# Head mixing: value products of an older unit interleaved with score products of a newer one

## What was changed

`scores` and `values` become `score` and `value`, which give one product each, and `scores_and_values(t, o)` issues the scores of unit t and the values of unit o = t - 2 in one mixed order, in the same step. Number and shapes of the products stay as they are. In PSUM only the first narrow product of a sequence starts its bank; the three score passes of c=1 go on around those of c=0. `c_done` is given once for each sequence, behind its last wide score product, and the wait for the free score buffer stands behind the first value product.

```diff
@@ -633,48 +633,72 @@
                                             kt == 0, kt == KT - 1)
                     last.then_inc(p_done, 1)
 
-            def scores(t):
-                pe.wait_ge(bl_done, 2 * t + 2)
-                for s in range(2):
-                    at_least(pe, ml_done, 2 * (t - 1) + s + 1)
-                    for c in range(CPS):
-                        own = slice(s * SEQ + c * P, s * SEQ + (c + 1) * P)
-                        seen = slice(s * SEQ + c * P, (s + 1) * SEQ)
-                        hi, lo = bc[t % 2][:, 0, :, :], bc[t % 2][:, 1, :, :]
-                        last = three_passes(pe, ps_c[:, s, c * SEQ:c * SEQ + SEQ - c * P], hi[:, 0, own], lo[:, 0, own],
-                                            hi[:, 1, seen], lo[:, 1, seen], True, True)
-                    last.then_inc(c_done, 1)
-
-            def values(t):
+            def score(t, s, c, m):
+                own = slice(s * SEQ + c * P, s * SEQ + (c + 1) * P)
+                seen = slice(s * SEQ + c * P, (s + 1) * SEQ)
+                keys, queries = ((0, 0), (0, 1), (1, 0))[m]
+                return pe.matmul(ps_c[:, s, c * SEQ:c * SEQ + SEQ - c * P], bc[t % 2][:, keys, 0, own],
+                                 bc[t % 2][:, queries, 1, seen], start=c == 1 and m == 0,
+                                 stop=c == 0 and m == 2, skip_group_check=True)
+            def value(t, s, c, low):
                 i, g, q, j = place(t)
                 o = i % 2
-
-                if j == 0:
+                seen = slice(s * SEQ + c * P, (s + 1) * SEQ)
+                mine = slice(c * SEQ, c * SEQ + SEQ - c * P)
+                if low:
+                    return pe.matmul(ps_y[0:GCH, seen], vp[o][:, s * CPS + c, j, 0, :], m_l[t % 2][:, s, mine],
+                                     start=False, stop=(j == GH - 1 and s == 1 and c == CPS - 1),
+                                     skip_group_check=True)
+                return pe.matmul(ps_y[:, seen], vp[o][:, s * CPS + c, j, :, :].rearrange("p h q -> p (h q)"),
+                                 m_h[t % 2][:, s, mine], start=(j == 0 and s == 0 and c == 0), stop=False,
+                                 skip_group_check=True)
+            def scores_and_values(t, o):
+                i, g, q, j = place(o) if o is not None else (0, 0, 0, 0)
+                if o is not None and j == 0:
                     pe.wait_ge(vp_done, i + 1)
                     at_least(pe, y_evac, i)
                 for s in range(2):
+                    if o is not None:
+                        value(o, s, 0, False)
+                    if s == 0:
+                        pe.wait_ge(bl_done, 2 * t + 2)
+                    at_least(pe, ml_done, 2 * (t - 1) + s + 1)
+                    score(t, s, 1, 0)
+                    if o is not None:
+                        value(o, s, 0, True)
+                    score(t, s, 1, 1)
+                    if o is not None:
+                        value(o, s, 1, False)
+                        done = value(o, s, 1, True)
+                        if s == 1:
+                            done.then_inc(pv_done, 1)
+                    score(t, s, 0, 0)
+                    score(t, s, 1, 2)
+                    score(t, s, 0, 1)
+                    score(t, s, 0, 2).then_inc(c_done, 1)
+            def values(t):
+                i, g, q, j = place(t)
+                pe.wait_ge(ml_done, 2 * (t + 1))
+                for s in range(2):
                     for c in range(CPS):
-                        seen = slice(s * SEQ + c * P, (s + 1) * SEQ)
-                        mine = slice(c * SEQ, c * SEQ + SEQ - c * P)
-                        pe.matmul(ps_y[:, seen], vp[o][:, s * CPS + c, j, :, :].rearrange("p h q -> p (h q)"),
-                                  m_h[t % 2][:, s, mine], start=(j == 0 and s == 0 and c == 0), stop=False,
-                                  skip_group_check=True)
-                        last = pe.matmul(ps_y[0:GCH, seen], vp[o][:, s * CPS + c, j, 0, :], m_l[t % 2][:, s, mine],
-                                         start=False, stop=(j == GH - 1 and s == 1 and c == CPS - 1),
-                                         skip_group_check=True)
+                        value(t, s, c, False)
+                        last = value(t, s, c, True)
                 last.then_inc(pv_done, 1)
 
             for t in range(UNITS + 3):
                 if t < UNITS:
                     project(t)
-                if t == UNITS + 1:
-                    pe.wait_ge(ml_done, 2 * (UNITS - 1))
-                if t == UNITS + 2:
-                    pe.wait_ge(ml_done, 2 * UNITS)
-                if t >= 3:
+                if 1 <= t <= UNITS:
+                    scores_and_values(t - 1, t - 3 if t >= 3 else None)
+                if t > UNITS:
                     values(t - 3)
-                if 1 <= t <= UNITS:
-                    scores(t - 1)
 
         @block.scalar
         def _(act):
```

## The computation

```python
def chunk(h, inp):
    val_c, B_c, C_c, ld_c = inp
    cum = jnp.cumsum(ld_c, axis=1)
    cumh = cum.transpose(0, 2, 1)
    diff = jnp.where(mask, cumh[:, :, :, None] - cumh[:, :, None, :], -jnp.inf)
    CB = jnp.einsum('blhn,bmhn->bhlm', C_c, B_c)
    M = CB * jnp.exp(diff)
    val_ch = val_c.transpose(0, 2, 1, 3)
    Y = M @ val_ch + jnp.einsum('blhn,bhdn,blh->bhld', C_c, h, jnp.exp(cum)) + Dh * val_ch
    ...
```

## Where the time went without the edit

| | before |
|---|---|
| median of 3 runs | 2098.65 us (2098.51 to 2100.74) |
| profiled execution | 2096.27 us, its span 2094.5 us |
| TensorE busy in the span | 1936.9 us (92%), 11814 products |
| VectorE, ScalarE, GpSimd busy | 1504.5 us (72%), 1080.5 us (52%), 1213.4 us (58%) |
| stretch 900 to 1000 us (head mixing): TensorE, VectorE, ScalarE, GpSimd busy | 100.00, 79.76, 60.37, 64.67 us |
| granted TensorE clock in that stretch | 1.00 |
| head mixing on TensorE: first and last value product start | 213.1 us, 1462.4 us |

### Profiler output for the unedited kernel

One profiled execution on the slowest core, in us unless ns is written; L12 is line 12 of the kernel. 1 busy time (PEld: TensorE's weight loads), 2 busy tenths in 40 slices (PEclk: granted clock), 3 DMA queues, 4 the chain that ended last, 5 costly groups with the idle time before them and its releaser, 6 DMA issues. The chain is left out here.

```text
span 2094.5 us, 33996 instructions
## 1 busy us (share of the span) xinstructions
PE 1936.9 (92%) x11814; PEld 1719.2 (82%) x11814; DVE 1504.5 (72%) x2468; ACT 1080.5 (52%) x1881; POOL 1213.4 (58%) x1730
## 2 busy tenths in 40 slices
PE   3774999999999999999999999999886799999997
PEld 3763998998999999989999999898784688888886
DVE  6994777777777778778778778777457456666663
ACT  3664556556556566556556556555434233333332
POOL 2553666666666666666666666664434455555553
PEclk9886999999999999999999999999997899999998
DMA  3336433423434424334334434430746321112200
GB/s 103 129 122 170 94 64 86 104 63 77 100 65 79 99 63 82 97 63 83 94 66 84 93 67 84 72 68 16 194 138 231 107 61 61 51 56 60 55 21 21
DMA packets 137989, 180.25 MB, mean 86 GB/s; under 512 B 43216, under 2 KB 83312, under 8 KB 137840
## 3 DMA queue, kind: packets, MB, share of 16 engines
q1 hardware_dynamic: 137840, 178.34, 34.4%
HBM read 135.54 MB, written 42.76 MB: 85 GB/s over the span
## 5 line engine op out<-in xcount | busy, mean ns | idle before, releaser
L602 POOL TENSOR_SCALAR mix_dec<-mix_cum,c_cumT 128x256 f32<-128x256 f32 (+1 forms) x1024 | 416.2, 426 | 415.7 <-DVE mix_ps_c L744 407.1
L736 DVE TENSOR_TENSOR mix_bc<-mix_ps_p,mix_bc 128x512 fp32r<-128x512 f32 x512 | 346.9, 687 | 198.5 <-ACT mix_bc L699 123.9
L706 ACT ACTIVATE mix_m_h<-mix_ps_c 128x384 fp32r<-128x384 f32 x512 | 248.8, 492 | 417.6 <-DVE mix_ps_c L744 403.0
L71 PE MATMUL mix_ps_p<-m_xh,mix_w_h 128*128 128x512 f32 x1024 | 413.2, 403 | 13.8 <-DVE mix_w_l L713 10.5
L72 PE MATMUL mix_ps_p<-m_xl,mix_w_h 128*128 128x512 f32 x1024 | 400.8, 391 | 0.0
L73 PE MATMUL mix_ps_p<-m_xh,mix_w_l 128*128 128x512 f32 x1024 | 400.3, 391 | 0.0
L608 POOL TENSOR_TENSOR mix_dec<-mix_dec,mix_mask 128x512 f32<-128x512 f32 x256 | 330.4, 1291 | 21.3
L744 DVE TENSOR_TENSOR mix_ps_c<-mix_ps_c,mix_dec 128x384 f32<-128x384 f32 x512 | 286.5, 565 | 53.5 <-PE mix_ps_c L73 35.5
L72 PE MATMUL mix_ps_c<-mix_bc 128*128 128x256 f32 (+1 forms) x1024 | 286.1, 279 | 0.0
L71 PE MATMUL mix_ps_c<-mix_bc 128*128 128x256 f32 (+1 forms) x1024 | 283.9, 277 | 0.6 <-DVE mix_m_l L753 0.6
L73 PE MATMUL mix_ps_c<-mix_bc 128*128 128x256 f32 (+1 forms) x1024 | 283.6, 277 | 0.0
(11 more groups left out here) (239 smaller groups left out, 3933.3 us busy)
## 6 DMA issues: line engine op xcount, KB each, us to landing
mix_cum<-cum_scratch SPq DMA_DIRECT2D x64, 1024.0 KB, 9.1
vT_scratch<-e_vs SPq DMA_DIRECT2D x16, 512.0 KB, 3.2
val_scratch<-e_vtok SPq DMA_DIRECT2D x16, 512.0 KB, 2.7
mix_w_raw<-w_bc SPq DMA_DIRECT2D x32, 256.0 KB, 4.5
mix_vst<-val_scratch SPq DMA_DIRECT2D x128, 64.0 KB, 6.9
mix_vT<-vT_scratch SPq DMA_DIRECT2D x64, 128.0 KB, 2.8
y_scratch<-mix_yst SPq DMA_DIRECT2D x64, 128.0 KB, 2.5
out_yb<-y_scratch SPq DMA_DIRECT2D x64, 128.0 KB, 3.0
```

What stands on the lines that cost most here:

```text
L71: pe.matmul(out, wh, xh, start=start, stop=False, skip_group_check=skip)
L602: last = pool.tensor_scalar(dec[t % 3][:, s, c * SEQ:c * SEQ + w], cum[i % 3][:, j, s * SEQ + c * P:(s + 1) * SEQ], ncumT[:, tile, g * GH ...
L706: act.activation(m_h[(t - 1) % 2][:, s, :], ps_c[:, s, 0:LW], ACT.Copy).then_inc(mh_done, 1)
L736: v.tensor_tensor(bc[t % 2][:, 1, b, :], ps_p[(2 * t + b) % PB][:], f32(bc[t % 2][:, 0, b, :]), ALU.subtract).then_inc(bl_done, 1)
```

## On the chip

The kernel now needs 0.82% less time.

| | before | after |
|---|---|---|
| median | 2098.58 us (4 runs, 2096.07 to 2100.74) | 2080.27 us (4 runs, 2074.32 to 2083.16) |
| profiled execution | 2096.27 us, span 2094.5 us | 2083.16 us, span 2081.3 us |
| a normal step of the head mixing | 4.93 us | 4.83 us |
| a step behind an evacuation (each fourth) | 4.93 us | 4.93 us |

The change made the kernel faster by 0.8%: the ratio is 0.9918, with a 95% interval of 0.9902 to 0.9934. The step times are medians that I worked out from the starts of the first projection product of successive steps in the two traces. The granted TensorE clock in the stretch 900 to 1000 us was 1.00, as before, so the clock does not account for the difference.

What follows compares the result with a forecast made beforehand. The prediction took TensorE's stream of products to bound the head mixing. Two losses of 0.053 us fewer in 253 units, 27 us, gave 2072 us, with the possible 6 us loss left out; range 2065 to 2084 us.

Steps and rivals of the forecast that it cites:

- TensorE's stream of products: Head mixing: TensorE is busy throughout in steady state, waits before products about a microsecond; only time lost between products can move.
- eight losses before and six after: Head mixing, per unit: narrow products followed by 128-column weights lose 0.053 us each; two fewer in 253 units give 27 us.
- each fourth unit: Unit after an evacuation: the single score buffer barely comes free in time; up to 0.1 us may be lost, 6 us.
- the reading of the margin: After an evacuation: VectorE's first low part there near 1001.3, scores starting at about 1001.5, which holds, barely.
- A failure of the margin by 0.6 us in each fourth unit: Slower case in head mixing: 0.6 us lost in each of 64 units, 38 us, time 2110 us; chance of slower 0.05.

## Looking back

### Why the prediction was right, and what it mis-sized

**What bounds the kernel.** The prediction took the head mixing to cost what TensorE's stream of products costs. That held: an exchange of two products in the changed order, with the same products and the same work on all other engines, moved the kernel from 2080.27 to 2105.14 us (from 0.9918 to 1.0038 of the time of the kernel before, which was measured beside each).

**The main cause.** The kernel became 18.3 us faster because two waits for weights in each unit fell away, which made a normal step 0.10 us shorter. The new order puts one low value product of each sequence, the wide one, behind a narrow product. Its load of 64 weight columns (the next load starts 0.06 us later) fits behind a narrow product (0.06 us between starts); a load of 128 columns (0.11 us) does not. So of eight places in a unit where the product waits for its weights, six remain. This is shown from three sides: with the wide low product put back behind a wide one, and all else still mixed, the step went from 4.83 to 4.95 us and the kernel to 2105.14 us; with 128 weight columns in the low products the step went to 5.05 us and the kernel to 2138.32 us; and alternating wide and narrow score products in the kernel before, without the values, gained nothing (2104.7 us against 2096.64 us). Mixing as such gained nothing here; the 64 columns behind a narrow product did.

**The count and the price.** The prediction counted eight losses before and six after, at 0.053 us. Its unit would be 0.106 us shorter; normal steps went from 4.927 to 4.827 us, 0.100 us, by the median of the starts in the trace. Over 253 units that is 25.3 us instead of 27.

**The term that was mis-sized.** The prediction saw that each fourth unit, in which VectorE has evacuated the value sums just before, would hardly get its score buffer in time, named up to 0.1 us for it, or 6 us, and then left it out of its 2072 us. The full 0.1 us was lost: these steps take 4.93 us, as before the change. With the 63 of them that gives back 6.4 us. The new order itself causes this: the first score starts behind one value product instead of eight, which used up a margin that the old order had. With the evacuation moved between VectorE's two decay products, these steps too took 4.83 us, which shows the wait. The step that failed is the reading of the margin. The prediction put the end of VectorE's low part at 1001.3 us and the score's start at 1001.5 us and called the difference of 0.2 us enough. But the score's weights are loaded first: in a normal step of the changed kernel the load starts 0.11 us ahead of the product, and behind an evacuation it started 0.11 to 0.12 us after the low part's end. These two already use up the 0.2 us. The low part also started only 0.54 us ahead of the first value product, where it had 0.60 us before the change.

**What else was given back.** By the starts in the trace the step at a change of weights took another 0.2 us, seven times, or 1.4 us, and the first three steps of the stage took 1.1 us longer than before. Together: 25.3 - 6.4 - 1.4 - 1.1 = 16.4 us, against 16.3 us by which the stretch of projection products became shorter in the profiled executions; the last steps, behind the last projection, gave back another 0.5 us. The medians differ by 18.3 us. The trace shows the first of these terms as the same wait for the score buffer, 0.3 us instead of 0.1 us, in a step in which VectorE also splits the next weights; no run tested it alone. The cause of the 1.1 us and the 0.5 us is open. The prediction had none of these terms: with all that it named, the 6 us included, its sum would have ended at 2078 us, and the measured 2080.27 us lies in its range of 2065 to 2084 us because the range was wider than its terms.

**The other side.** A failure of the margin by 0.6 us in each fourth unit, which would have ended at 2110 us, did not come: the margin failed by a sixth of that.

### What to carry to other kernels

Where TensorE is the bound and its moving operands are narrow, compare the time between two starts with the time between two weight loads, by shape: products with fewer weight columns are worth most directly behind the narrow ones, as they were in this kernel. Before reordering for this, look up which buffer the moved products need and how long before its first use, the weight load included, it comes free in the worst step, not in the usual one, and put the loss found there into the sum instead of into the range alone.

### What was not expected of the hardware

A loss changes its bearer with the order, not its size: three narrow score products in a row show it on two narrow and one wide product (276, 273 and 331 ns), the alternating order on each wide one (333 ns), so the row that looks slow need not be the one to mend. Alternating was even 0.03 us a unit slower (4.96 against 4.93 us), a difference that shows in the projection products behind the mixed part and that stays open. And a wait of a score for VectorE that lengthened a step by 0.1 us left no idle time in TensorE's rows, since the products there overlap; only the starts show it.
